# Domain attention on one core: T and the values as quarter products, softmax rows at a pitch of 64, x copied in two batches an iteration, gamma and beta gathered once a block

## The edit

T is formed by four products of 64x64 matrices a chunk, one for each half of the contraction rows and each half of the output rows, in place of two products with block diagonal matrices of 128x128; the other half of x comes from a second copy with the halves swapped (`xsw`), and the matrix table halves. The values are formed by ten products of 64 rows in place of five of 128, each sample of a pair on its own half of rows and columns, so that ScalarE copies them without a mask. Softmax rows lie at a pitch of 64 in place of 50, which puts the second sample's keys on partition 64 after the transpose (114 columns in place of 100). `xbd` and `xsw` are loaded in two batches an iteration (chunks 0 to 2, chunks 3 and 4; four DMAs each), issued behind the matrices; before, each chunk had its own two DMAs. T reads x from these copies and waits for them. The transposed x is taken out of a single PSUM bank in three lumps in place of two. The orders on TensorE, ScalarE and GpSimd change, and gamma and beta are gathered once a block of five iterations, with GpSimd's loop unrolled over a block.

```diff
@@ sync: x copies @@
+            def load_x(t, g):
+                lo, hi = X_LOADS[g]
+                p0 = chunk(t, lo) % (U * ITS * 2) * PC
+                for s in range(2):
+                    mine, other = slice(s * E, (s + 1) * E), slice((1 - s) * E, (2 - s) * E)
+                    px = bass.ds(p0, (hi - lo) * PC)
+                    sp.dma_start(xbd[mine, lo:hi, :, s, :].rearrange("p u q j -> p (u q) j"), xt[mine, px, :]
+                                 ).then_inc(xb_in[g], 16)
+                    sp.dma_start(xsw[mine, lo:hi, :, :].rearrange("p u q j -> p (u q) j"), xt[other, px, :]
+                                 ).then_inc(xb_in[g], 16)
...
-                        if u == 0 and "xt_on" in on:
-                            sp.wait_ge(S["xt_ev"], t * 2)
-                        ge(sp, S["s_mm"], c - 4)
-                        ge(sp, S["v_mm"], c - 4)
-                        for s in range(2):
-                            r = slice(s * E, (s + 1) * E)
-                            sp.dma_start(xbd[r, u, :, s, :], xt[r, pairs(c), :]).then_inc(xbd_in[u], 16)
-                    if u == 0 and "bk" in on:
+                    if "front" in on and u == 1:
+                        sp.wait_ge(S["xt_ev"], t // ITS * (ITS * 3))
+                        sp.sem_inc(S["sp_go"], 1)
+                        ge(sp, S["v_mm"], (t - 5) * U - 2)
+                        load_x(t, 0)
+                    if u == 3 and "bk" in on:
...
+                    if "front" in on and u == 4:
+                        ge(sp, S["v_mm"], (t - 5) * U)
+                        load_x(t, 1)
@@ gpsimd: gamma and beta @@
-                    if u == 2 and "ln" in on:
+                    if u == 2 and "block" in on:
...
                         pool.indirect_dma_start(
                             gb_sb[:, :, :].rearrange("p a e -> p (a e)"), None, gb_tab,
@@ scalar: the order of a slot, the values' copies @@
...
+                    if "xt" in on and u == 3:
+                        x_out(t, 0, on)
+                    if "xt" in on and u == 4:
+                        x_out(t, 2, on)
+                    if "front" in on:
...
+                        nc.scalar.activation(t_sb[:, b, :, :, :],
+                                             ps_t2[:, :, 0:HW_].rearrange("p r (q i) -> p q r i", q=PC),
+                                             ACT.Copy).then_inc(S["t_ev"], 1)
+                    if "xt" in on and u == 3:
+                        x_out(t, 1, on)
...
                         for s in range(2):
+                            r = slice(s * E, s * E + F)
                             last = nc.scalar.activation(
-                                vbd[0:TOK, b, :, :, s, :],
-                                ps_v[0:TOK, 0:PC * E].rearrange("p (q h d) -> p q h d", q=PC, h=H),
-                                ACT.Copy, scale=vmask[0:TOK, s:s + 1])
+                                vbd[r, b, :, :, s, :],
+                                ps_v[r, 0:PC * E].rearrange("p (q h d) -> p q h d", q=PC, h=H), ACT.Copy)
                         last.then_inc(S["v_ev"], 1)
+                        act.wait_ge(S["sub_done"], c + 1)
+                        nc.scalar.activation(e_sb[0:TOK, b, :, 0:F], e_sb[0:TOK, b, :, 0:F], ACT.Exp
+                                             ).then_inc(S["e_exp"], 1)
@@ tensor: the slot of after, in its order (AV, the transposes of ps_bk and rt as before) @@
+                    if lagged(on, u, 3):
...
+                        for q in range(PC):
+                            last = nc.tensor.transpose(
+                                ps_pt[0:ROWS, q * TOK:(q + 1) * TOK], e[:, q * 2 * E:q * 2 * E + ROWS],
+                                ident[0:TOK, 0:TOK])
+                        last.then_inc(S["pt_mm"], 1)
                     if lagged(on, u, 4):
...
+                    if "front" in on:
+                        c = chunk(t, u)
+                        pe.wait_ge(a_in[u], (t - 4) * 16)
+                        pe.wait_ge(xb_in[X_LOAD_OF[u]], (t - 4) * 64)
+                        ge(pe, S["t_ev"], c)
+                    if lagged(on, u, 1):
+                        c, b = chunk(t, u, 1), (u - 1) % U
+                        ge(pe, S["v_ev"], c)
+                        pe.wait_ge(S["t_ev"], c + 1)
+                        ge(pe, S["sub_done"], c)
...
+                        last.then_inc(S["s_mm"], 1)
+                    if "xt" in on and u == 3:
+                        x_turn(t, 1)
+                    if "front" in on:
+                        for r, e in ((0, 0), (1, 1), (0, 1), (1, 0)):
+                            k = slice(r * E, (r + 1) * E)
+                            xs = xbd[k, u, :, e, :] if r == e else xsw[k, u, :, :]
+                            last = nc.tensor.matmul(ps_t2[e * E:(e + 1) * E, r, 0:HW_], a_sb[k, u, r ^ e, :], xs,
+                                                    start=True, stop=True)
+                        last.then_inc(S["t_mm"], 1)
+                    if lagged(on, u, 1):
+                        b = (u - 1) % U
+                        for q in range(PC):
+                            for s in range(2):
+                                k = slice(s * E, (s + 1) * E)
+                                last = nc.tensor.matmul(ps_v[s * E:s * E + F, q * E:(q + 1) * E],
+                                                        xbd[k, b, q, s, :], wv[k, :], start=True, stop=True)
+                        last.then_inc(S["v_mm"], 1)
...
+                    if "xt" in on and u == 2:
+                        pe.wait_ge(S["xc_done"], t + 1)
+                        x_turn(t, 0)
+                    if "xt" in on and u == 3:
+                        x_turn(t, 2)
```

More of the change, by code:

```diff
@@ L41 @@
 TOK = 2 * F
+ROWS = E + F
 W = PC * TOK
@@ L45 @@
 ROUND = float(3 << 22)
-XT_LUMPS = [(0, 5), (5, 5)]
+XT_LUMPS = [(0, 4), (4, 3), (7, 3)]
 BK_LUMPS = [(0, 3), (3, 3), (6, 4)]
+X_LOADS = [(0, 3), (3, 5)]
+X_LOAD_OF = [0, 0, 0, 1, 1]
 BUF3 = [0, 1, 2, 0, 1]
@@ L76, in over, with over_blocks @@
                 body(t, on)
+def over_blocks(eng, windows, body):
+    for lo, hi, on in windows_to_spans(windows):
+        t = lo
+        while t < hi:
+            first = (t - 12) % ITS == 0 and "ln" in on
+            n = (hi - t) // ITS
+            if first and n > 1:
+                with eng.Fori(0, n) as i:
+                    for r in range(ITS):
+                        body(i * ITS + (t + r), on | {"block"} if r == 0 else on)
+                t += n * ITS
+            else:
+                body(t, on | {"block"} if first else on)
+                t += 1
 def ge(eng, sem, value):
@@ L104, in sem @@
             return ctx.enter_context(nc.semaphore(name))
-        ps_t, ps_s, ps_pt, ps_v, ps_y, ps_bk = (
+        ps_s, ps_pt, ps_v, ps_y, ps_bk, ps_xt = (
             ctx.enter_context(nc.psum_tensor(n, [P, 512], F32))
-            for n in ("ps_t", "ps_s", "ps_pt", "ps_v", "ps_y", "ps_bk"))
-        ps_xt = ctx.enter_context(nc.psum_tensor("ps_xt", [P, 2, 512], F32))
-        a_banks = [(ps_xt[:, 0, :], ps_xt[:, 1, :]), (ps_y, ps_bk)]
+            for n in ("ps_s", "ps_pt", "ps_v", "ps_y", "ps_bk", "ps_xt"))
+        ps_t2 = ctx.enter_context(nc.psum_tensor("ps_t2", [P, 2, 512], F32))
+        ps_t = ps_t2[:, 0, :]
+        a_banks = [(ps_t2[:, 1, :], ps_xt), (ps_y, ps_bk)]
         ident = sb("ident", [P, P])
@@ L116, in build @@
         wv = sb("wv", [P, E])
-        a_tab = sb("a_tab", [P, D, H, 2, E])
+        a_tab = sb("a_tab", [P, D, H, E])
         wres = sb("wres", [P, P])
-        vmask = sb("vmask", [P, 2])
         three2 = sb("three2", [P, 1])
@@ L126, in build @@
         xbd = sb("xbd", [P, U, PC, 2, F])
-        a_sb = sb("a_sb", [P, U, H, 2, E])
+        xsw = sb("xsw", [P, U, PC, F])
+        a_sb = sb("a_sb", [P, U, H, E])
         t_sb = sb("t_sb", [P, 3, PC, H, F])
-        e_sb = sb("e_sb", [P, U, W])
-        gdom = e_sb[P - 1:P, :, :].rearrange("p u w -> p (u w)")[:, 0:NG].bitcast(I32)
+        e_sb = sb("e_sb", [P, U, 2 * PC, E])
+        gdom = e_sb[P - 1:P, :, :, :].rearrange("p u g j -> p (u g j)")[:, 0:NG].bitcast(I32)
         pt_sb = sb("pt_sb", [P, 3, W])
@@ L198, in build @@
         gdom_f = xtf[0:1, o0:o0 + NG].bitcast(I32)
-        assert TOK < P and NG <= U * W and o0 + NG <= F * RING
+        assert ROWS < P and NG <= U * 2 * PC * E and o0 + NG <= F * RING
         names = """ids_in w_in wk_in_s wvr_in gb_in_s gb_done gdom_in samp oh_done perm_mm pool_c
@@ L210, in build @@
         a_in = [sem(f"a_in{b}") for b in range(U)]
-        xbd_in = [sem(f"xbd_in{b}") for b in range(U)]
+        xb_in = [sem(f"xb_in{g}") for g in range(len(X_LOADS))]
         block = ctx.enter_context(nc.Block())
@@ L236, in _ @@
             for s in range(2):
-                sp.dma_start(wv[s * E:(s + 1) * E, :], w_v).then_inc(S["wvr_in"], 16)
-                for h in range(H):
-                    c0 = h * E + s * HD
+                for r in range(H):
+                    h = r ^ s
```

(160 more changed lines are left out.)

12 lines of the change are left out of this document (6 added, 6 removed).

## What the kernel has to compute

```python
idx = domain_ids - 1
keys   = einsum('bfe,eo->bfo', inputs, W_key)
values = einsum('bfe,eo->bfo', inputs, W_Value)
querys = einsum('bfe,beo->bfo', inputs, W_Query_domains[idx])
# two heads of 32 features
scores = einsum('bihd,bjhd->bhij', q, k) / sqrt(32)
out = einsum('bhij,bjhd->bihd', softmax(scores), v).reshape(b, f, e)
out = relu(out + einsum('bfe,eo->bfo', inputs, W_Res))
# layer norm over the 64 features, eps 1e-6, gamma and beta by domain
out = (out - mean) * rsqrt(var + eps) * ln_scale[idx][:, None, :] + ln_bias[idx][:, None, :]
```

## The kernel as it stood

| | before |
|---|---|
| time, median of 3 runs | 8423.83 us (8422.12 to 8425.48) |
| the profiled execution: time, span | 8423.83 us, 8421.7 us |
| TensorE matmul / weight load busy | 8107.8 us (96%) / 7204.0 us (86%) |
| VectorE / ScalarE / GpSimd busy | 6155.1 (73%) / 6153.4 (73%) / 6049.8 us (72%) |
| mean granted TensorE clock | 0.989 of full speed |
| DMA | 1,899,855 packets, 1080.88 MB, 128 GB/s |
| start of one iteration to the next | 24.7 us |

### Its profile

One profiled execution on the slowest core, in us unless ns is written; L12 is line 12 of the kernel. 1 busy time (PEld: TensorE's weight loads), 2 busy tenths in 40 slices (PEclk: granted clock), 3 DMA queues, 4 the chain that ended last, 5 costly groups with the idle time before them and its releaser, 6 DMA issues.

```text
span 8421.7 us, 288439 instructions
## 1 busy us (share of the span) xinstructions
PE 8107.8 (96%) x91083; PEld 7204.0 (86%) x91083; DVE 6155.1 (73%) x10882; ACT 6153.4 (73%) x12245; POOL 6049.8 (72%) x6948
## 2 busy tenths in 40 slices
PE   6999999999999999999999999999999999999995
PEld 4888888888888888888888888888888888888884
DVE  5677777777777777777777777777777777777775
ACT  2777777777777777777777777777777777777773
POOL 1577777777777777777777777777777777777776
PEclk8999999999999999999999999999999999999997
DMA  1444444444444445444444444444444444444442
GB/s 46 109 132 134 132 133 132 134 132 135 131 135 130 134 132 135 131 134 132 133 133 132 133 132 132 132 133 132 134 131 134 132 134 132 133 132 134 132 126 78
DMA packets 1899855, 1080.88 MB, mean 128 GB/s; under 512 B 1600560, under 2 KB 1811896, under 8 KB 1899827
## 3 DMA queue, kind: packets, MB, share of 16 engines
q1 hardware_dynamic: 1783667, 639.34, 29.8%
q0 software_dynamic: 116160, 441.18, 18.0%
HBM read 238.21 MB, written 216.28 MB: 54 GB/s over the span
## 4 chain that ended last, share of the span: by engine, by line
PE 68%; DMA 12%; SPq 11%; issue 4%; ACT 3%; DVE 1%; POOL 1%; ACTq 0%; POOLq 0%; DVEq 0%
PE ps_t L731 15%; PE ps_s L773 12%; PE ps_y L742 11%; DMA a_sb<-a_tab 11%; PE ps_v L790 10%; PE ps_y L797 6%; PE ps_xt L754 5%; PE ps_pt L783 5%; SPq L275 5%; PE ps_bk L764 3%; SPq L282 3%; ACT xt L651 3%; SPq L264 2%; PE ps_y L695 0%; ACTq L651 0%
## 5 line engine op out<-in xcount | busy, mean ns | idle before, releaser
L356 POOL TENSOR_TENSOR e_sb<-e_sb,sm 100x500 f32<-100x500 f32 x1650 | 1850.2, 1121 | 1251.7 <-DVE sm L552 1243.4
L564 DVE TENSOR_REDUCE mx<-ps_s 100x10 f32<-100x500 f32 x1650 | 1115.2, 676 | 1538.4 <-PE ps_s L773 1426.0
L731 PE MATMUL ps_t<-xt,a_sb 128*128 (+1 forms) x6600 | 1695.2, 379 | 139.0 <-DMA a_sb<-a_tab 138.1
L773 PE MATMUL ps_s<-xbd,t_sb 128*100 128x100 f32 x16500 | 1777.9, 255 | 0.0
L790 PE MATMUL ps_v<-wv,xbd 128*100 128x64 f32 x16500 | 1678.8, 249 | 0.0
L773 PEld LDWEIGHTS ps_s<-xbd,t_sb 128*100 128x100 f32 x16500 | 1604.7, 168 | 37.6
L671 ACT ACTIVATE e_sb<-e_sb 100x500 f32<-100x500 f32 x1650 | 1022.6, 620 | 818.4 <-DVE e_sb L569 774.2
L790 PEld LDWEIGHTS ps_v<-wv,xbd 128*100 128x100 f32 x16500 | 1587.0, 168 | 0.0
L658 ACT ACTIVATE pt_sb<-ps_pt 100x500 f32<-100x500 f32 x1650 | 968.5, 587 | 818.7 <-PE ps_pt L783 735.1
L731 PEld LDWEIGHTS ps_t<-xt,a_sb 128*128 128x128 f32 x6600 | 1228.7, 190 | 387.6 <-issue 256.0
L742 PEld LDWEIGHTS ps_y<-pt_sb,vbd 100*64 100x64 f32 x33000 | 1095.5, 137 | 531.0 <-issue 529.8
(11 more groups left out here) (105 smaller groups left out, 9317.9 us busy)
## 6 DMA issues: line engine op xcount, KB each, us to landing
a_sb<-a_tab SPq DMA_DIRECT2D x1650, 128.0 KB, 2.1
xbd<-xt SPq DMA_DIRECT2D x3300, 62.5 KB, 2.2
yst<-yt SPq DMA_DIRECT2D x330, 625.0 KB, 4.0
xin<-in_x,x_idx POOLq DMA_INDIRECT x660, 3.9
out_y<-o_sb,o_idx POOLq DMA_INDIRECT x660
gb_sb<-gb_scratch,g_idx POOLq DMA_INDIRECT x330, 3.8
xt<-in_w_q SPq DMA_DIRECT2D x1, 128.0 KB, 3.0
g_tab<-gdom_scratch SPq DMA_DIRECT2D x5, 6.4 KB
```

The source lines that it names most:

```text
L356: nc.gpsimd.tensor_tensor(v, v, r, ALU.mult).then_inc(S["e_norm"], 1)
L564: nc.vector.tensor_reduce(out=mx[0:TOK, b, :], in_=sv, axis=AX_X, op=ALU.max).then_inc(S["max_done"], 1)
L731: last = nc.tensor.matmul(ps_t[:, h * HW_:(h + 1) * HW_], a_sb[:, u, h, :, :].rearrange("p s e -> p (s e)"), xt[:, pairs(c), :].rearrange( ...
L773: last = nc.tensor.matmul(ps_s[0:TOK, q * TOK:(q + 1) * TOK], t_sb[:, BUF3[b], q, :, :].rearrange("p h i -> p (h i)"), xbd[:, b, q, :, :]. ...
```

## Forecast, written ahead of the run

TensorE, busy 96% of the span, was taken as the bound. Saving 810 us, with the matrix wait removed and block-boundary waits cancelling, summed to 7,614 us; the prediction was 7,630 us, within 7,330 to 8,100.

## On the chip

The edit cost 4.6% of the run time.

| | before | after |
|---|---|---|
| time, median of 4 runs | 8423.64 us (8422.12 to 8425.48) | 8811.92 us (8793.58 to 8815.32) |
| ratio to before | | 1.0456, 95% interval 1.0438 to 1.0475 |
| TensorE matmul / weight load busy | 8107.8 / 7204.0 us | 7720.8 / 6534.0 us |
| VectorE / ScalarE / GpSimd busy | 6155.1 / 6153.4 / 6049.8 us | 6290.0 / 6266.3 / 5757.1 us |
| mean granted TensorE clock | 0.989 | 0.951 |

A forecast was written before the change was run, and what follows sets the result against it.

The forecast's parts named there:

- Quarters at once, T halved: T on TensorE: eight records on four array quarters run at once, taking 0.42 us a chunk instead of 0.84, 0.42 saved.
- The values at 0.72 us: Values on TensorE: 20 records a chunk take 0.72 us like the attention product, instead of 0.85, saving 0.13.
- The rival: Values' row halves serialize on one PSUM bank: 1.70 us a chunk, about 9,230 us total; 6% together with quarters not overlapping.
- The net of 0.49 us a chunk saved on T, values and softmax transposes, 810 us: TensorE's 1,650 chunks: 0.42 saved on T, 0.13 on values, 0.06 lost on softmax transposes; 810 us in all.
- 0.06 lost on the softmax transposes: Softmax transposes on TensorE grow from 100 to 114 columns, costing 0.06 us more a chunk.
- Waits for x at the 66 block boundaries only, about 2 us each: T waits there for four x copies, issued in 0.62 us each, landing 2.2 us later; cancels the 138 us matrix wait saved.
- late copies in every iteration: Side case at T's wait for x: copies late in every iteration by 1 us each cost 330 us; no separate chance given.
- ScalarE and VectorE near 84%: Both engines, 18.6 us of a 24.7 us iteration before, would stand near 84% of the new iteration.

## Looking back

### Why the time rose though the quarters paid

**The main cause.** The copies of x for chunks 0 to 2 reach TensorE too late in nearly every iteration: by 2.0 us in four of the five iterations of a block (533 us in all), by 4.0 us in the first (253 us). In the four, they are released by the values of chunk 2, a slot and a half before the next iteration needs them; four issues in a row and 5.5 us of landing, 8.6 us from the release to the last landing (4016.1 to 4024.7 in one iteration of the trace), don't fit into the 6.8 us until TensorE runs out of work (4022.9). In the first iteration of a block, SyncE also waits until ScalarE has taken out the new block's x. With the same bytes but chunk 0's copies in a batch of their own, released two slots earlier, the waits in the four iterations were gone, and the kernel took 8137 us in place of 8812 and beat the 8424 of before.

**The sum, in steps of TensorE.** A step is the time from the first record of one group to that of the next, without idle time; sums are taken per chunk between 1,000 and 7,000 us, times 1,650. The steps at full clock are those of a run of after's program with nine products added whose result isn't used (called filler), which keep TensorE busy in front of the wait for the copies; the filler's own time is left out.

| per chunk, us | before | full clock, after's program | after |
|---|---|---|---|
| T | 0.956 | 0.473 | 0.507 |
| values | 0.853 | 0.654 | 0.708 |
| scores | 0.912 | 1.057 | 1.093 |
| softmax transposes | 0.431 | 0.524 | 0.546 |
| attention, residual, `ps_xt`, `ps_bk` | 1.706 | 1.722 | 1.761 |
| idle | 0.083 | | 0.562 |

Steps: 4.86 to 4.43, 706 us saved. Lower clock: 4.43 to 4.62, 305 us lost. Idle: 0.083 to 0.562, 790 us lost. 8424 - 706 + 305 + 790 = 8813, against 8812 measured. Steps and idle time make up the whole loop, so the sum must close; what shows the parts is the runs. Of the idle time, 786 us are waits for copies (138 us for matrices before), and 136.5 us are waits until ScalarE has emptied the single bank of `ps_xt` between two lumps (4.6 us before), which the forecast had put at nothing.

**Quarters at once, T halved: right.** The forecast took T from 0.84 us to 0.42, by the pieces of the chain of waits. By steps it went from 0.956 to 0.473: 0.48 saved where 0.42 was set.

**The values at 0.72 us: right in kind, a little too dear.** Their step is 0.65 us, so 0.20 us was saved where 0.13 was set. The rival, that two row halves writing one PSUM bank would go one after the other and cost 1.70 us, is refuted: 20 records in 0.65 us, the two halves of a pair starting 0.007 us apart and the next pair 0.05 us later, with both halves in `ps_v` on different partitions. The Trainium skill, "TensorEngine Tiling (Array Packing)", Gotcha 1, says that row tiles can't use one bank at a time; for disjoint partitions the measurement decides against it.

**The net of 0.49 us a chunk saved on T, values and softmax transposes, 810 us: slightly high.** It was 0.43, 706 us. The forecast had 0.06 lost on the softmax transposes (0.09) and nothing on the scores, whose records are unchanged but whose step grew by 0.15. The traces divide this by the neighbours. Before, the scores took 0.881 us behind the transposes of `ps_bk` and 0.962 directly behind the attention product; in the run with filler they took 0.975 behind the filler and 1.055 behind the attention product, in front of T each time. So standing in front of T's 64x64 products goes with 0.09 us more, and standing behind the attention product, in every slot now and in two of five before, with 0.08 more: 0.09 and 0.05 of the 0.15. No run changed this order alone. "TensorEngine Tiling (Array Packing)" in the Trainium skill, Key Properties, says that a change of tiling mode drains TensorE: the direction agrees.

**Waits for x at the 66 block boundaries only, about 2 us each: the step that failed.** Four copies, each issued in 0.62 us and landing 2.2 us later, were to be late only there. Two things were wrong. The size: 2.2 us was the row for 62.5 KB, and copies of 187.5 KB landed in 5.4; at the boundaries the wait was 4.0 us, not 2. And the place: the forecast didn't set release, four issues and landing of a whole batch against the time until the next iteration needs it, and 533 us of waits stood in the iterations between the boundaries, where it had nothing. In all 786 us stood where some 130 had been set; with the swapped copies left out, so that a batch was two DMAs, the wait fell to 176 us and the time to 8076. An estimate from these parts, 8424 - 706 - 138 (matrices) + 132 (`ps_xt`, 136.5 less 4.6) + 132 (the waits as forecast), gives about 7,850 us, inside the range of 7,330 to 8,100: the late copies and the clock behind them carried the time out of it. The forecast did name late copies in every iteration, at 330 us for 1 us each, but as a side case; the wait was 2.4 us and its price higher still.

**The granted clock: missing in the forecast.** It stood at 2.4 GHz through the loop before. After, it falls to 1.2 GHz for a while behind many of the waits. With the filler in front of the wait and the copies landing as long after their issue as ever, the mean granted clock went from 0.951 to 0.988 and the time fell by 254 us, near the 305 of the sum (which uses that run's steps, so the two aren't independent).

**ScalarE and VectorE near 84%: no limit as far as the runs went.** With chunk 0's copies early they are 76 and 77% busy, and TensorE 92%; its waits for VectorE in front of the scores come to 51 us. No run came to the iteration of some 22.3 us that the 84% belong to; the shortest iterations took 23.1 us. Gamma and beta once a block wasn't tried alone; GpSimd's busy time fell by 293 us, and TensorE's list of waits of after has 2.4 us for GpSimd.

**What stays open.** With chunk 0's copies in a batch of their own, 290 us of waits for copies remain, all in the first iteration of a block, and 118 us for the bank of `ps_xt`; how much would go with another order at the block boundaries, or with a second bank, wasn't tried.

### What to carry to other kernels

When transfers are gathered into batches, write down for each batch the moment at which its last buffer comes free, the issues in a row, the landing time of the new size, and the moment of use: a batch starts with its last buffer and is done with its last copy, so both ends move the wrong way. Going to the other extreme can be no better: with five batches an iteration SyncE, which issues them, had no release left to wait for between block boundaries and couldn't make up its stop there (8592 us in one run); three batches gave 8137. Read such waits by their place in the outer loop: the mean of 2.4 us hid one wait of 2.0 and one of 4.0 us, with different releases. On TensorE, price an idle stretch of 2 us that returns in each iteration with the slower clock behind it, here about 0.4 us for each 1 us of idle time (305 us for 786).

### What the runs showed of the hardware

- Landing time grew with the size of one copy between the same buffers: 2.2 us for 62.5 KB (before), 4.6 and 4.5 us for 125 KB (chunk 0's copies in a batch of their own), 5.4 and 5.5 us for 187.5 KB (after). With two copies of 187.5 KB in a batch in place of four it was 5.3 us. The swapped copy, whose rows are contiguous on both sides, landed no sooner than the other, whose rows are cut into pieces of 200 bytes; the two shared the queue.
- Four 64x64 products on four quarters took half the time of two products of full width: the eight records of T have a median step of 0.473 us, the four records before had 0.937.
- The step of a group of records changed with its neighbours though its records were the same: ten score records took 0.881 us between transposes, 0.962 behind the attention product, 0.975 in front of T's 64x64 products, and 1.055 with both.
- Nine products of the identity an iteration, 2.1 us of work for nothing in the place of the wait, made the kernel 254 us faster than after; the mean granted clock was 0.988 in place of 0.951.
